# First chunk of the left weights and of x^T loaded in halves, multiplied by quarters; warm-up one product shorter

## What was changed

The first warm-up list loses its third product (128 columns). The first chunk of the left weights and the first chunk of x^T are each loaded by two transfers, split in the middle of their 512 columns, with a semaphore for each transfer. The four products of chunk 0 become eight of 256 columns, in four groups of two, ordered by which halves they need; `start` is set only in the product of a bank's first 256 columns, not in that of its second. VectorE also waits for the first halves before it reads the chunks. Chunks 1 to 3 are as before.

```diff
--- before.py
+++ after.py
@@ -41,7 +41,7 @@
 BANK = 512
 BANKS = 8
 DMA = 16
-WARM_UP = (512, 512, 128)
+WARM_UP = (512, 512)
 HI, LO = 0, 1
 L, G = 0, 1
 WL, WG, WV, WO, WVO = range(5)
@@ -194,6 +194,8 @@
         x_loaded = [signal(f"x_piece{n}_loaded") for n in range(len(x_pieces))]
         wl_loaded = [signal(f"wl{c}_loaded") for c in range(DC)]
         w_loaded = {n: [signal(f"w{n}_half{h}_loaded") for h in range(2)] for n in (WG, WV, WO)}
+        first_x_loaded = signal("first_x_loaded")
+        first_wl_loaded = signal("first_wl_loaded")
         scalars_loaded = signal("scalars_loaded")
         mask_loaded = signal("mask_loaded")
         rows_loaded = signal("rows_loaded")
@@ -352,7 +354,10 @@
         @block.sync
         def _(sp):
             for c in range(DC):
-                sp.dma_start(w32[WL][:, c, :], WlT[c * P:(c + 1) * P, :]).then_inc(wl_loaded[c], DMA)
+                if c == 0:
+                    sp.dma_start(w32[WL][:, 0, 0:D // 2], WlT[0:P, 0:D // 2]).then_inc(first_wl_loaded, DMA)
+                part = slice(D // 2 if c == 0 else 0, D)
+                sp.dma_start(w32[WL][:, c, part], WlT[c * P:(c + 1) * P, part]).then_inc(wl_loaded[c], DMA)
 
             sp.wait_ge(x_loaded[-2], DMA)
             for n, src in ((WG, Wg_blocks.rearrange("c p d e -> p c (d e)")),
@@ -542,12 +547,24 @@
                         out_product(i, last_out[part][:, 0:D // 2], halves_of_d[part])
 
             def left_first_half():
-                for d in range(DC):
+
+                quarter = [slice(0, BANK // 2), slice(BANK // 2, BANK)]
+                pe.wait_ge(first_wl_loaded, DMA)
+                pe.wait_ge(first_x_loaded, DMA)
+                for chunks, x_half in ((0, 0), (0, 1), (1, 0), (1, 1)):
+                    if (chunks, x_half) == (0, 1):
+                        pe.wait_ge(x_loaded[0], DMA)
+                    if (chunks, x_half) == (1, 0):
+                        pe.wait_ge(wl_loaded[0], DMA)
+                    for c in range(chunks * DC // 2, (chunks + 1) * DC // 2):
+                        nc.tensor.matmul(setup_bank(c)[:, quarter[x_half]], w32[WL][:, 0, c * P:(c + 1) * P],
+                                         xT32[:, 0, 0, quarter[x_half]], start=(x_half == 0), stop=False)
+                for d in range(1, DC):
                     pe.wait_ge(wl_loaded[d], DMA)
                     pe.wait_ge(x_loaded[d], DMA)
                     for c in range(DC):
                         last = nc.tensor.matmul(setup_bank(c), w32[WL][:, d, c * P:(c + 1) * P], xT32[:, 0, d, :],
-                                                start=(d == 0), stop=(d == DC - 1))
+                                                start=False, stop=(d == DC - 1))
                         if d == DC - 1:
                             last.then_inc(proj_ready, 1)
                         if (d, c) == (DC - 2, 1):
@@ -655,7 +672,10 @@
             for n, (h, c0, c1) in enumerate(x_pieces):
                 start = (h * DC + c0) * P * BANK
                 piece = xT[start:start + (c1 - c0) * P * BANK].rearrange("(p c n) -> p c n", p=P, c=c1 - c0)
-                nc.scalar.dma_start(xT32[:, h, c0:c1, :], piece).then_inc(x_loaded[n], DMA)
+                first = BANK // 2 if n == 0 else 0
+                if first:
+                    nc.scalar.dma_start(xT32[:, h, c0:c1, 0:first], piece[:, :, 0:first]).then_inc(first_x_loaded, DMA)
+                nc.scalar.dma_start(xT32[:, h, c0:c1, first:], piece[:, :, first:]).then_inc(x_loaded[n], DMA)
 
             def split_x(h, c):
 
@@ -893,6 +913,8 @@
                                                ALU.mult, ALU.subtract).then_inc(x_lo[1], 1)
 
             dve.wait_ge(ident_ready, 1)
+            dve.wait_ge(first_wl_loaded, DMA)
+            dve.wait_ge(first_x_loaded, DMA)
             for c in range(DC):
                 dve.wait_ge(wl_loaded[c], DMA)
                 last = top_of(wpart[:, WL, c:c + 1], w32[WL][:, c, :])
```

## The program it belongs to

```python
z_l = einsum('bnd,ed->bne', x, W_lang)          # the "left" projection
z_g = einsum('bnd,ed->bne', x, W_grav)
v   = einsum('bnd,ed->bne', x, W_V)
zn  = z_l / maximum(norm(z_l), EPS)
A_l = maximum(zn @ zn^T, 0) * not_eye
A_g = exp(-max(|z_g_n|^2 + |z_g_m|^2 - 2 z_g z_g^T, 0) / (2 sigma^2)) * not_eye
K   = w_l * rownorm(A_l * adj) + (1 - w_l) * rownorm(A_g * adj)
y   = layernorm(x + (K @ v) @ W_O^T)
```

## The kernel as it stood

| | before |
|---|---|
| device time, median of 2 runs | 188.3 us (187.74 to 188.87) |
| the profiled execution's own time | 187.96 us |
| its span on the slowest core, all cores | 186.2 us, 183.5 to 186.2 us |
| TensorE (PE) busy | 178.4 us, 96% of the span |
| VectorE (DVE), ScalarE (ACT), GpSimd (POOL) busy | 75%, 39%, 48% |
| chain that ended last | PE 87%, DVE 7%, DMA 3% |
| L549, the 16 float32 products (32 records) | 16.1 us busy |
| chunk of the left weights, 256 KB, issue to landing | 8.3 us median of 4 |
| chunk of x^T, 256 KB, issue to landing | 8.9 us median of 4 |

### Its profile

The page is one execution under the profiler, slowest core; times in us unless marked ns, Lnnn a source line. Parts: engine busy times, 40 slices in busy tenths (PEclk is TensorE's granted clock), DMA queues, the critical chain, the costliest instruction groups (busy, mean ns, idle before and its releaser), DMA issues.

```text
span 186.2 us, 2806 instructions; the slowest of 8 cores (183.5 to 186.2 us)
## 1 busy us (share of the span) xinstructions
PE 178.4 (96%) x1044; PEld 97.7 (52%) x1044; DVE 139.3 (75%) x259; ACT 71.9 (39%) x129; POOL 89.7 (48%) x109
## 2 busy tenths in 40 slices
PE   7799999999999999999999999999999999999980
PEld 3344444444444599645664564545464755544570
DVE  0387797997872139997998969889969999967132
ACT  0200964932922203023218135162425436565440
POOL 2000994724000000125399746458457987998621
PEclk9999999999999999999999999999999999999998
DMA  5894986970000000000000520305962202120321
GB/s 104 232 303 148 259 306 246 341 318 0 2 4 0 0 0 4 4 0 2 0 0 0 53 49 19 65 4 124 242 166 47 46 14 70 33 93 0 116 113 56
DMA packets 13468, 16.68 MB, mean 90 GB/s; under 512 B 8336, under 2 KB 8592, under 8 KB 13328
## 3 DMA queue, kind: packets, MB, share of 16 engines
q1 hardware_dynamic: 11552, 12.32, 22.5%
q10 hardware_dynamic: 1904, 4.19, 8.3%
HBM read 12.58 MB, written 2.10 MB: 79 GB/s over the span
## 4 chain that ended last, share of the span: by engine, by line
PE 87%; DVE 7%; DMA 3%; issue 1%; POOLq 0%; DVEq 0%; POOL 0%
PE banks L418 25%; PE banks L525 22%; PE banks L456 22%; PE banks L549 9%; PE banks L573 6%; DMA xT<-xT 3%; PE banks L494 1%; DVE sq L971 1%; DVE wvo L876 1%; PE banks L505 1%; DVE e_row L970 1%; DVE low_l L987 1%; DVE a_row L970 1%; PE banks L448 0%; DVE vo L981 0%
## 5 line engine op out<-in xcount | busy, mean ns | idle before, releaser
L456 PE MATMUL banks<-zg 128*128 128x128 f16 (+3 forms) x216 | 25.0, 272 | 0.0
L456 PE MATMUL banks<-zl 128*128 128x128 f16 (+3 forms) x216 | 24.9, 272 | 0.0
L418 PE MATMUL banks<-wvo,xs 128*128 128x512 f16 x96 | 22.0, 379 | 0.1
L525 PE MATMUL banks<-vo,wl 128*128 128x512 f16 x96 | 21.7, 379 | 0.0
L525 PE MATMUL banks<-vo,wg 128*128 128x512 f16 (+1 forms) x120 | 21.6, 336 | 0.0
L418 PE MATMUL banks<-xs,wg 128*128 128x512 f16 x96 | 21.0, 379 | 0.0
L456 PEld LDWEIGHTS banks<-zl 128*128 128x128 f16 x216 | 16.3, 98 | 8.1
L456 PEld LDWEIGHTS banks<-zg 128*128 128x128 f16 x216 | 16.4, 100 | 7.2
L1275 POOL TENSOR_TENSOR norm<-sq,half 128x8 f32<-128x8 f32 x1 | 1.7, 1666 | 34.0 <-DVE sq L971 34.0
L549 PE MATMUL banks<-xT,low_l 128*128 128x512 f32 x32 | 16.1, 661 | 1.3 <-DMA xT<-xT 1.3
L525 PEld LDWEIGHTS banks<-vo,wg 128*128 128x128 f16 x120 | 11.7, 98 | 8.3 <-issue 0.2
(11 more groups left out here) (153 smaller groups left out, 318.7 us busy)
## 6 DMA issues: line engine op xcount, KB each, us to landing
mask<-adj SPq DMA_DIRECT2D x1, 4096.0 KB, 23.0
xs<-x ACTq DMA_DIRECT2D x1, 2048.0 KB, 11.4
y<-xs SPq DMA_DIRECT2D x7, 256.0 KB, 2.1
low_l<-WlT SPq DMA_DIRECT2D x4, 256.0 KB, 8.3
xT<-xT ACTq DMA_DIRECT2D x4, 256.0 KB, 8.9
xT<-xT ACTq DMA_DIRECT2D x2, 512.0 KB, 11.9
low_l<-Wg_blocks SPq DMA_DIRECT2D x2, 512.0 KB, 6.0
low_l<-Wv SPq DMA_DIRECT2D x2, 512.0 KB, 8.9
```

The source lines that it names most:

```text
L418: last = nc.tensor.matmul(out, left(a, c), right(b, c), start=(n == 0), stop=(n == len(passes) - 1))
L456: last = nc.tensor.matmul(gram[k][:, place], z[k][:, l, c, tokens], z[k][:, r, c, others], start=(c == 0 and n == 0), stop=(c == DC - 1 an ...
L525: last = nc.tensor.matmul(out, left[:, a, j, :], vo[:, b, j, cols], start=(n == 0), stop=(n == len(passes) - 1))
```

## Expected

TensorE, busy 96% of the span, was taken to bound the kernel; starting real products 1.7 us sooner was to gain 0.85 to 1.75 us, likeliest 1.4, giving 186.9 us, range 185.4 to 188.6.

## Timing with the edit

The kernel now needs 14.3% more time.

| | before | after the change |
|---|---|---|
| device time, median | 188.23 us (187.33 to 213.66, 10 executions) | 214.88 us (214.45 to 215.81, 11 executions) |
| the profiled execution's own time | 187.96 us | 214.28 us |
| spans of the eight cores | 183.5 to 186.2 us | 184.9, 186.0, 212.1, 212.2, 212.3, 212.5, 184.9, 186.2 us |

The kernel is slower by 14%: ratio 1.1431, 95% interval 1.1391 to 1.1471. The forecast was 186.9 us. Executions in which the cores of one die alone ran long are left out of the ratio and kept in the medians; both say the same.

The account below looks back on a forecast made before the run.

Parts of the forecast that it names:

- everything behind is TensorE work that shifts along: Float16 products after the maximum of x: all later TensorE work moves earlier with the start, by at most 1.75 us.
- The one rival that the prediction named: Half rows of 1 KB load more slowly; later chunks and maximum of x land later, clock rises later: 189.8 us, no own chance.
- the halves would be there near 5.0 us: First chunks: 262 KB through by about 3.4 us, seen 1.4 us later; real products start near 5.0 instead of 6.68 us.
- the 94 that the forecast went by: DMA rate in GB/s in the first 4 us before the change (376 KB), used to time the first halves' landing.
- the 0.85 us at the low end of the forecast's sum: Least total gain from the earlier start of real products; the sum was 0.85 to 1.75 us, its worth depending on pace.
- the forecast 1.4 us: Likeliest total gain from the earlier start, within 0.85 to 1.75 us, giving 186.9 us.

## Review

### Why the prediction was wrong

**What decided it.** The halved loads set off a drop of TensorE's clock. The granted clock went from 1.00 to 0.81 at about 22 us and came back after some 160 us, on neighbouring pairs of cores (0 and 1, 2 and 3, and so on), and TensorE is busy 96% of the span. In the profiled execution after the change four cores had this drop and took 212.1 to 212.5 us; the other four took 184.9 to 186.2 us. The kernel is timed by its slowest core, so one dropped pair is enough: no execution with a dropped pair took less than 212.85 us. The halved loads are the part of the change that does it: with them alone the kernel took 214.52 us, where the kernel before took 187.52 us in the same rounds, and 24 of 32 pairs dropped against 5 of 68. With the shorter warm-up alone it took 187.41 us (2 of 48 pairs). It hangs on the warm-up products too: with all of the change and no warm-up at all the kernel took 187.66 us (2 of 48 pairs), where the change as it is took 214.65 us (22 of 32) and the kernel before 187.22 us (3 of 68). This holds for the chips on which the kernel before seldom drops. On another chip it dropped in 7 of 7 executions, 17 of 28 pairs, and there the halved loads alone made it no more frequent (7 of 7 executions, 10 of 28 pairs).

**Which cores drop, and for how long.** The windows show 0.81 as a third level of the granted clock beside 1.00 and 0.50. Dense products on all eight cores do not bring it by themselves: in the profiled execution of the kernel before TensorE was busy 176.0 to 178.4 us on every core and none dropped, and that kernel dropped in 3 of 17 executions on one chip, in 4 of 17 on another and in 7 of 7 on a third. It struck pairs of cores and not dies: in the profiled execution of the change cores 4 and 5 dropped (clock 0.856 and 0.853) while 6 and 7 of the same die did not (0.997 and 0.987). And the load did not hold it: in that execution it ended at 182 to 183 us, while core 5's TensorE was busy for all of the time from 183 to 200 us.

**The step that failed first: "everything behind is TensorE work that shifts along".** The forecast took the clock of the later 165 us as unchanged and put that at nothing. The runs showed about 160 us at 0.81 in its place, worth 27 us on a dropped core. The profile of before gave no sign of it, with 0.992 to 0.998 on every core, but that profile was one execution. The kernel before has executions of 213.6 us too (3 of the 10 timed with the change). It stood at an edge, and with the first 20 us changed a little it fell to the other side. The one rival that the prediction named, slower loads that cost 1 us and 0.5 us more of a slow clock, had the right beginning and priced its end at 189.8 us; it had no level of 0.81 in it.

**The start on the core that was slowest before.** The forecast was that the halves would be there near 5.0 us, so that products start 1.7 us sooner. On that core both first halves had landed by 4.01 us, when TensorE, which waits for both, began its first weight load from them, and the DMA moved 136 GB/s in the first 4 us instead of the 94 that the forecast went by. The products started at 4.41 instead of 6.68 us, and ran at full clock from the start (16 records in 3.62 us). So the earlier start held, but the full clock was luck. It had come by 4.01 us (a weight load of 0.19 us), while a weight load at 3.91 us still took 0.34 us before the change, and until then TensorE had done the same warm-up work in both kernels. On two other cores, 0 and 4, the weight loads fell to 0.19 us later than before, at 6.84 and 6.78 us against 4.70 and 5.30 us. And the core was taken for all: before the change the first products already began at 4.90 to 5.61 us on five cores and at 6.11 us on a sixth, and ran at or near full clock there: their first 20 records took 8.75 to 9.01 us, against 10.77 us on the slowest core. These six had idled at most 1.0 us for the load. No run shows the 0.85 us at the low end of the forecast's sum, a gain on work at a slow pace behind the start: with the change this core's real products ran at full clock from their first one, and of the 2.27 us by which they came sooner 0.3 us were left at the float16 products.

**The later chunks.** The forecast left their landing where it was. With the change VectorE took the second chunk of the left weights at 7.74 to 9.74 us, median 8.8, and at 7.09 to 9.14 us, median 7.8, before; and it had the maximum of x at 16.4 to 17.3 us against 15.3 to 17.05 us. With the halved loads alone, on another chip, the median for the second chunk was 8.1 us. On the core that was slowest before, TensorE, now early, idled 2.03 us for the second chunk; its granted clock was 0.50 from 12 to 14 us; and the float16 products behind the float32 ones began at 22.35 instead of 22.65 us. So 0.3 us of the forecast 1.4 us came. On six others, where TensorE waits for the maximum of x, the float16 products began 0.4 to 1.4 us later than before. Cores that kept their clock show the sum: a median span of 185.2 us with the change against 184.0 us before on one chip, and 184.5 us against 183.95 us with the halved loads alone on another. From these medians one may estimate that without the drop the change would be slower by about half a per cent, not faster.

**What sets off the drop, as far as the traces go.** Why the halved loads do it stays open; what follows is a reading of traces and isn't shown by an experiment. The last piece of x^T is now there at nearly the same time on the two cores of a pair, by VectorE's maximum of x right behind it: that began 0.8 to 1.6 us apart before the change and 0.1 to 0.5 us apart after it. The later maximum of x then makes TensorE stand on both cores at the same time, just before its product, and they start again together. Seven traces, those of both kernels as first timed and five more, are not from the chip on which the kernel before drops in every execution. In them, with each core's times counted from its own first instruction, the two pauses overlap by 0.5 us or more in 13 pairs, and 12 of these dropped; these 12 are all the dropped pairs, and their drop began at 21.8 to 22.6 us. The overlap is less in 15 pairs, and none of these dropped. The line at 0.5 us is drawn after the fact and isn't sharp: two pairs that overlap by 0.46 and 0.56 us kept the clock, and the cores of a dropped pair seem to begin about 0.2 us apart: on cores 2 and 3 after the change the drop began at 22.3 and 22.1 us and ended at 182.0 and 181.8 us of their own times (worked out from windows of 1 us). If that is one moment on both, one of the 12 overlaps by 0.3 us only. The other 14 pairs that kept the clock overlap by 0.1 us at most.

That the two cores begin the float16 products together isn't enough by itself: without a warm-up three pairs began them within 0.2 us of each other, with no common pause before, and kept the clock; their maxima of x had also begun within 0.6 us of each other. But those cores had also run their first products at the slow pace (weight loads of 0.34 us, and 5.5 to 6.5 us for the 16 records that took 3.62 us on core 7 after the change), so whether the common pause or the longer time at full clock counts stays open. The traces of the chip on which the kernel before drops in every execution speak against the pause as the whole cause. There the drop also came at 11.1 to 13.5 us, before any such pause, and four pairs whose pauses overlapped by 0.7 to 0.95 us kept the clock. Adding 1.2 us to the wait for the maximum of x in the kernel before was tried on that chip alone, where it couldn't be told (213.7 us, 9 of 20 pairs, against 213.48 us and 17 of 28).

### What to carry to other kernels

Where all cores keep TensorE busy, look at the spans and granted clocks of all cores and at every time of the kernel before, not at the slowest core of one execution: here a few executions 14% above the rest said that the kernel stood next to a drop of the clock, and a change of one microsecond at the start cost 27. Test such a change on more than one chip and count the pairs that drop. And before a load is cut to start earlier, ask on how many cores its wait was there at all, and what lands later for it.

### What the runs showed of the hardware that was not expected

- The mean granted clock was lower on both cores of a neighbouring pair or on neither, in all 127 executions whose cores are listed. 66 times one pair of a die (cores 0 to 3, or 4 to 7) fell while the other stayed, as in the profiled execution of the change: 0.854 and 0.852 on cores 2 and 3, 0.998 and 0.988 on cores 0 and 1.
- In all eight profiled executions with a drop the clock stayed at 0.81 for 159.6 to 161.5 us (an estimate from windows of 1 us, the first and the last taken as part 1.00 and part 0.81), wherever the drop began: from about 22 to 182 us after the change, from 13 until 174 us on a core with the halved loads alone on the chip that drops in every execution. With the change and the long warm-up on that chip it began between 26 and 28 us and was at 1.00 again from 186 us (core 2, rows below). But four executions that were not profiled took 218.7 to 223 us, with pairs at a mean clock of 0.81 to 0.83. At a level of 0.81 that means, by estimate, 190 to 215 us of drop; and the pair at 0.92 in one of them means about 80 us. No trace shows either.

```profile
26.00:28.00 2.00, 2.00 (x10) 0.88 (x9) 2.00 (x3) 0.00 (x0) 2.00 (x4) 0.85 0.09 23
...
184.00:186.00 2.00, 2.00 (x11) 1.19 (x10) 0.74 (x5) 0.37 (x2) 1.95 (x3) 0.81 0.35 131
186.00:188.00 2.00, 2.00 (x12) 1.03 (x11) 1.79 (x5) 0.00 (x0) 1.62 (x3) 1.00 0.00 0
```

- The same kernel before dropped in 7 of 7 executions on one chip and in 3 of 17 and 4 of 17 on two others.
- With the first two 256 KB loads cut in halves (288 packets more, 13,756 against 13,468) VectorE took the second chunk later in the median of the cores: 8.8 us with the whole change against 7.8 us before, and 8.1 us with the halved loads alone, on another chip, where it was 7.6 us with the shorter warm-up alone.
